# Turning the heads and the norm with transposing DMAs instead of TensorE in an attention block

**Profiler page.** The page is one execution under the profiler, slowest core; times in us unless marked ns, Lnnn a source line. Parts: engine busy times, 40 slices in busy tenths (PEclk is TensorE's granted clock), DMA queues, the critical chain, the costliest instruction groups (busy, mean ns, idle before and its releaser), DMA issues. The chain is left out here.

```text
span 2021.4 us, 47884 instructions
## 1 busy us (share of the span) xinstructions
PE 1732.0 (86%) x14452; PEld 1210.5 (60%) x14453; DVE 1384.5 (68%) x3426; ACT 1135.5 (56%) x3896; POOL 1127.4 (56%) x1108
## 2 busy tenths in 40 slices
PE   4999999999999999999999965788994999699910
PEld 2667666766766776676676644454553777466600
DVE  5787788778778777878877744666664666566623
ACT  4777777777777777777777744333431444233400
POOL 4666666766666666676667610354652000777666
PEclk8999999999999999999999975899997999899955
DMA  4000000000000000000000036524333333455544
GB/s 122 12 6 12 16 16 5 10 16 5 10 16 16 5 10 16 5 10 16 8 7 10 6 90 136 193 95 167 109 127 108 121 120 114 131 178 179 175 134 129
DMA packets 114439, 134.44 MB, mean 67 GB/s; under 512 B 12348, under 2 KB 103629, under 8 KB 114381
## 3 DMA queue, kind: packets, MB, share of 16 engines
q1 hardware_dynamic: 99789, 94.88, 15.8%
q0 software_dynamic: 13440, 37.77, 6.0%
q10 hardware_dynamic: 1152, 1.05, 0.2%
HBM read 74.93 MB, written 58.72 MB: 66 GB/s over the span
## 5 line engine op out<-in xcount | busy, mean ns | idle before, releaser
L260 POOL TENSOR_TENSOR probs<-probs,inverse 128x512 f32<-128x512 f32 x384 | 393.9, 1040 | 210.1 <-DVE inverse L505 210.1
L337 ACT ACTIVATE probs<-scores,bias 128x128 f32<-128x128 f32 (+1 forms) x1024 | 418.6, 417 | 12.5
L499 DVE TENSOR_REDUCE negmax<-scores 128x2 f32<-128x512 f32 (+1 forms) x384 | 260.8, 683 | 109.6 <-PE scores L713 107.2
L246 POOL TENSOR_TENSOR rotated<-products 128x320 f32<-128x320 f32 x256 | 218.9, 876 | 73.9 <-DVE products L481 73.9
L253 POOL TENSOR_TENSOR stacked<-rotated,stacked 128x640 f16<-128x640 f32 x128 | 181.2, 1416 | 104.1 <-DVE stacked L487 104.1
L713 PE MATMUL scores<-k_t,q_t 128*128 128x128 f16 (+1 forms) x2048 | 229.9, 246 | 0.0
L724 PE MATMUL ring<-ident,probs 128*128 128x128 f32 x1536 | 217.7, 276 | 11.7 <-DVE pt L509 8.9
L481 DVE TENSOR_TENSOR products<-proj,table 128x640 f32<-128x640 f32 x256 | 196.7, 808 | 31.9 <-PE proj L676 31.3
L724 PEld LDWEIGHTS ring<-ident,probs 128*128 128x128 f32 x1536 | 166.8, 141 | 76.5 <-issue 44.9
L736 PE MATMUL heads_out<-pt,values 128*64 128x512 f32 x768 | 193.0, 609 | 16.8 <-DVE o_lo L524 12.1
L1077 POOL DMA_INDIRECT rows_scratch<-rows,placeu x128 | 132.9, 1038 | 132.4 <-DVE placeu L1247 93.9
(11 more groups left out here) (217 smaller groups left out, 3662.8 us busy)
## 6 DMA issues: line engine op xcount, KB each, us to landing
e_x_in<-rows_scratch SPq DMA_DIRECT2D x160, 128.0 KB, 2.0
hidden_scratch<-e_y SPq DMA_DIRECT2D x160, 128.0 KB, 1.8
rows_scratch<-zeros SPq DMA_DIRECT2D x56, 128.0 KB
gu<-_ffn_expert_gate_up_dram SPq DMA_DIRECT2D x16, 352.0 KB
x_in<-in_L_attn_x_dram SPq DMA_DIRECT2D x16, 256.0 KB, 3.0
x_res<-in_L_attn_x_dram SPq DMA_DIRECT2D x16, 256.0 KB, 2.8
x_scratch<-x_out SPq DMA_DIRECT2D x16, 256.0 KB, 2.2
x<-x_scratch SPq DMA_DIRECT2D x8, 512.0 KB, 5.2
```

The lines of the kernel that those rows point to most:

```text
L246: pool.tensor_tensor(out[:, :, a], halves[:, 0, :, a], halves[:, 1, :, 1 - a], ALU.add).then_inc(s_rot, 1)
L260: pool.tensor_tensor(pr, pr, inverse[:, u, 0:heads].unsqueeze(2).broadcast_to([P, heads, keys]), ALU.mult).then_inc(s_norm, 1)
L337: last = act.activation(probs[:, u, h * keys:(h + 1) * keys], scores[u % 3][:, h * keys:(h + 1) * keys], ACT.Exp, bias=bias[:, u, h:h + 1] ...
L499: dve.tensor_reduce(negmax[:, u, 0:heads], scores[u % 3][:, :].rearrange("p (h k) -> p h k", k=keys), AX.X, ALU.max, negate=True).then_inc ...
```

**Old kernel.**

| what | before |
|---|---|
| time, median of 3 runs (lowest, highest) | 2019.19 us (2018.03, 2021.58) |
| time of the profiled execution, and its span | 2023.11 us, 2021.4 us |
| TensorE busy over the span | 1732.0 us (86%) |
| TensorE busy, 500 to 1100 us | 584.65 of 600 us, granted clock 1.00 |
| VectorE, ScalarE, GpSimd busy, 500 to 1100 us | 472.83, 445.32, 409.99 of 600 us |
| DMA engines' busy share, 500 to 1100 us | 0.04, moving 11 GB/s |

**Computes.**

```python
x = _layernorm(x, axis=-1)
q = (x @ Wq).reshape(B, T, HQ, DH).transpose(0, 2, 1, 3)
kv = (x @ Wkv).reshape(B, T, 2, HK, DH)
k = jnp.repeat(kv[:, :, 0].transpose(0, 2, 1, 3), g, axis=1)
v = jnp.repeat(kv[:, :, 1].transpose(0, 2, 1, 3), g, axis=1)
q = q * cos + _rotate_half(q) * sin
k = k * cos + _rotate_half(k) * sin
scores = jnp.einsum('bhqd,bhkd->bhqk', q, k) * DH ** (-0.5)
scores = jnp.where(causal, -jnp.inf, scores)
attn = jax.nn.softmax(scores, axis=-1)
out = jnp.einsum('bhqk,bhkd->bhqd', attn, v)
return out.transpose(0, 2, 1, 3).reshape(B, T, HQ * DH) @ Wo
```

**Change tried.** TensorE's transposes of the heads and of the norm go away, and so do their copies out of PSUM. The sync engine's queue issues DMAs that transpose from SBUF to SBUF: one for each row tile of a step (twelve blocks of 128x128 fp16, 384 KB) from `stacked` to one tile `heads_t`, and one per sequence (eight blocks, 256 KB) from `xn_parts` to `xn_t`. The heads of step `p + 2` are turned as soon as they are there, in two buffers for even and odd steps; before, they were turned at the start of the next step. `xn_t` has two buffers for even and odd sequences. The ring of PSUM banks now holds the probabilities only. The scores read their keys from `heads_t` as one or two runs of 128 elements. Some semaphores are merged, and the sync engine's list and TensorE's loop are laid out for pairs of sequences or unrolled.

```diff
-        xn_hi, xn_lo = sb("xn_hi", [P, TT, D], fp16), sb("xn_lo", [P, TT, D], fp16)
-        xn_t = sb("xn_t", [P, TT, 2, DB, P], fp16)
+        xn_parts = sb("xn_parts", [P, TT, 2, D], fp16)
+        xn_t = sb("xn_t", [P, 2, TT, 2, DB, P], fp16)
-        q_t = sb("q_t", [P, 2, TT, QS, P], fp16)
-        k_t = sb("k_t", [P, 2, 2, KVS, TT, P], fp16)
+        heads_t = sb("heads_t", [P, 2, TT, RH + KVS, P], fp16)
...
+            def turn_xn(b):
+                sp.wait_ge(s_xn_lo, b + 1)
+                if b >= 2:
+                    sp.wait_ge(s_proj, per_step(b - 1, 0, TT, 0))
+                sp.dma_start_transpose(xn_t[:, b % 2].rearrange("p t s c n -> p (t s c) n"),
+                                       xn_parts[:].rearrange("p t s d -> p (t s d)")).then_inc(s_xn_t, 16)
+            def turn_heads(b, p, t):
+                sp.wait_ge(s_lo, per_step(b, p, TT, t + 1))
+                sp.wait_ge(s_swap, per_step(b, p, TT, t + 1))
+                if t == 0 and not (isinstance(b, int) and b == 0 and p < 2):
+                    sp.wait_ge(s_scores, per_step(b, p - 1, UNITS, 0))
+                sp.dma_start_transpose(heads_t[:, p % 2, t], stacked[:, t].rearrange("p h s d -> p (h s d)"))\
+                    .then_inc(s_heads_t[t], 16)
+            def sequence(b):
+                for p in range(STEPS):
+                    more = b + 1 < n_seq
+                    if p == 0 and b:
+                        store(b - 1)
+                    if p == 1 and b + 2 < n_seq:
+                        load_next(b + 1)
+                    if p == 1 and more:
+                        load_residual(b + 1)
+                    if p + 2 < STEPS or more:
+                        turn_heads(b, p + 2, 0)
+                    if p == LN_STEP and more:
+                        turn_xn(b + 1)
+                    if p + 2 < STEPS or more:
+                        turn_heads(b, p + 2, 1)
...
             def high_parts(b, p, t):
                 dve.wait_ge(s_rot, per_step(b, p, 2 * TT, 2 * t + 2))
+                if not (isinstance(b, int) and b == 0 and p == 0):
+                    dve.wait_ge(s_heads_t[t], per_step(b, p, 16, 0))
...
             def score(b, p, u):
-                if u == 0:
-                    emptied(pe, b, p - 1, ("T0", "T1", "T2"))
+                if u in (0, 2):
+                    pe.wait_ge(s_heads_t[t], per_step(b, p, 16, 16))
...
-                        last = pe.matmul(out[:, i * keys:(i + 1) * keys], q_t[:, p % 2, t, j * G + h0 + i],
-                                         k_t[:, p % 2, a, j].rearrange("p t n -> p (t n)")[:, 0:keys],
+                        last = pe.matmul(out[:, i * keys:(i + 1) * keys].rearrange("p (t n) -> p t n", n=P),
+                                         heads_t[:, p % 2, t, j * G + h0 + i],
+                                         heads_t[:, p % 2, 0:keys // P, QS + KVS * a + j], start=False, stop=i == heads - 1 and a == 1, skip_group_check=True)
...
-                if one:
-                    head_transposes(b, p, 0)
                 prob_transposes(b, p, 0)
                 if two:
-                    project(b, p + 2, 0, True)
+                    project(b, p + 2, 0, True, odd)
                 score(b, p, 5)
-                if one:
-                    head_transposes(b, p, 1)
-                    head_transposes(b, p, 2)
```

More of the change, by code:

```diff
@@ L103, in attention_block @@
         s_x, s_res, s_stored = sem("s_x"), sem("s_res"), sem("s_stored")
-        s_stat, s_moments, s_rstd = sem("s_stat"), sem("s_moments"), sem("s_rstd")
-        s_eps, s_rough = sem("s_eps"), sem("s_rough")
-        s_x1_stat, s_x1_pair = sem("s_x1_stat"), sem("s_x1_pair")
+        s_moments, s_norm_link, s_rough = sem("s_moments"), sem("s_norm_link"), sem("s_rough")
+        s_x1_link = sem("s_x1_link")
         s_passed = sem("s_passed")
@@ L110, in attention_block @@
         s_rot, s_hi, s_lo, s_swap = sem("s_rot"), sem("s_hi"), sem("s_lo"), sem("s_swap")
+        s_xn_t, s_heads_t = sem("s_xn_t"), [sem("s_heads_t0"), sem("s_heads_t1")]
         s_full = [sem("s_full0"), sem("s_full1")]
@@ L124, in attention_block, with ring_use, filled, emptied @@
         LN_STEP = 1
[L126 to L153, removed]
+        NORM_LINKS = TT + 4
+        def ring_use(b, p, u):
+            return u % 2, b * (STEPS * UNITS // 2) + (p * (UNITS // 2) + u // 2 + 1)
+        def filled(eng, b, p, u):
+            bank, n = ring_use(b, p, u)
             eng.wait_ge(s_full[bank], n)
             return ring[bank], s_free[bank]
-        def emptied(eng, b, p, names):
+        def emptied(eng, b, p, units):
             last = {}
-            for name in names:
-                bank, n = ring_use(b, p, name)
+            for u in units:
+                bank, n = ring_use(b, p, u)
                 last[bank] = n
@@ L164, in emptied, with previous_ring_use @@
                 eng.wait_ge(s_free[bank], n)
-        def previous_ring_use(pe, b, p, name):
-            bank, n = ring_use(b, p, name)
+        def previous_ring_use(pe, b, p, u):
+            bank, n = ring_use(b, p, u)
             if not isinstance(n, int) or n > 1:
@@ L212, in store @@
                 sp.dma_start(x1_dram[b].rearrange("(t p) d -> p t d", p=P), x_out[:]).then_inc(s_stored, 16)
+            def turn_xn(b):
[26 more added lines that the diff above has]
+                        turn_heads(b, p + 2, 1)
+            turn_xn(0)
             if n_seq > 1:
                 load_next(0)
[L216 to L223, removed]
+            for p in range(2):
+                for t in range(TT):
+                    turn_heads(0, p, t)
+            for b in range(n_seq):
+                sequence(b)
             store(n_seq - 1)
@@ L228, in _ @@
         def _(pool):
-            pool.memset(eps[:], EPS).then_inc(s_eps, 1)
+            pool.memset(eps[:], EPS).then_inc(s_const, 1)
             for m in (ident32, ident16, identb, causal):
                 pool.memset(m[:], 0.0).then_inc(s_const, 1)
-            pool.wait_ge(s_const, 4)
+            pool.wait_ge(s_const, 5)
             for m in (ident32, ident16, identb):
@@ L304, in high_xn @@
                 act.wait_ge(s_xn, b + 1)
-                act.activation(xn_hi[:], xn[:], ACT.Copy, scale=X_SCALE).then_inc(s_xn_hi, 1)
+                if not (isinstance(b, int) and b == 0):
+                    act.wait_ge(s_xn_t, b * 16)
+                act.activation(xn_parts[:, :, 0], xn[:], ACT.Copy, scale=X_SCALE).then_inc(s_xn_hi, 1)
             act.preload_act_table_set("natural_log_exp_and_others")
-            act.wait_ge(s_eps, 1)
+            act.wait_ge(s_const, 1)
             rough_rstd(0)
@@ L341, in exps @@
                 last.then_inc(s_exp, 1)
[L343 to L346, removed]
             def copy_p0(b, p, u):
-                bank, free = filled(act, b, p, f"P{u}")
+                bank, free = filled(act, b, p, u)
                 act.activation(pt0[:, u].rearrange("p g n -> p (g n)"), bank[:, :], ACT.Copy).then_inc(free, 1)
@@ L371, in step @@
                 copy_p0(b, p, 0)
-                if one:
-                    copy_k_t(b, p)
                 if p == 1 and not last:
@@ L385, in step @@
                 copy_p1(b, p, 3)
-                if p == LN_STEP and not last:
-                    copy_ln(b, p, 0)
                 if two:
@@ L392, in step @@
                 copy_p1(b, p, 5)
-                if p == LN_STEP and not last:
-                    copy_ln(b, p, 1)
                 if one:
@@ L400, in step @@
                     exps(b, p + 1, 4)
-            for t in range(TT):
-                copy_ln(0, -1, t)
             for k in range(1, STEPS):
@@ L411, in _ @@
             copy_values(0, 1, 0)
-            copy_k_t(0, -1)
             copy_values(0, 1, 1)
@@ L427, in norm_moments @@
                 for t in range(TT):
-                    dve.bn_stats(stats[:, t], x_in[:, t]).then_inc(s_stat, 1)
-                dve.wait_ge(s_stat, TT * b + TT)
+                    dve.bn_stats(stats[:, t], x_in[:, t]).then_inc(s_norm_link, 1)
+                dve.wait_ge(s_norm_link, NORM_LINKS * b + TT)
                 dve.sem_inc(s_passed, 1)
@@ L436, in norm_apply @@
                 dve.wait_ge(s_rough, 2 * b + 2)
-                dve.tensor_tensor(correction[:], rough[:], rough[:], ALU.mult).then_inc(s_rstd, 1)
-                dve.wait_ge(s_rstd, 4 * b + 1)
+                dve.tensor_tensor(correction[:], rough[:], rough[:], ALU.mult).then_inc(s_norm_link, 1)
+                dve.wait_ge(s_norm_link, NORM_LINKS * b + TT + 1)
                 dve.scalar_tensor_tensor(correction[:], moments[:, :, 1], EPS, correction[:], ALU.add,
[L440 to L445, removed]
+                                         ALU.mult).then_inc(s_norm_link, 1)
+                dve.wait_ge(s_norm_link, NORM_LINKS * b + TT + 2)
+                dve.tensor_scalar(correction[:], correction[:], -0.5, 1.5, ALU.mult, ALU.add).then_inc(s_norm_link, 1)
```

(78 more changed lines are left out.)

**Effect.** The kernel now needs 1.8% more time.

The changed kernel took 2056.28 us (median of 4 runs, 2054.19 to 2062.03) beside 2020.38 us for the kernel before: a ratio of 1.018, with a 95% interval of 1.0154 to 1.0207. It is 36 us slower, where 80 us faster was forecast.

The account below looks back on a forecast made before the run. TensorE was taken to bound attention. Of 93 us of transposes removed, 10 us were to become softmax waits and 3 us be lost at the start, leaving 80 us gained: 1939 us, range 1910 to 2000 us.

Parts of the forecast that it names:

- TensorE bounds the attention stage, so what leaves it shortens the time: Attention, 500 to 1100 us: TensorE busy 584.65 of 600 us, other three engines at or under 79%; most removed time is gained.
- The transposes hold TensorE for 93 us in all: TensorE: 24 transposes per step, 1.35 us, make 86 us over 64 steps; the norm's eight per sequence add 7 us.
- the heads have 6.6 us of room: Attention: from keys ready at 602.3 us to scores reading them, 7.9 us, or 6.6 us once the transposes between are gone.
- mean room of some 8 us per turn: DMA queue: as a whole it was said to have some 8 us for each turn.
- 3 us are lost at the start, where the first heads wait for a DMA: Kernel start: first heads now wait for a DMA, a loss of 3 us.
- 384 KB turn in about 3.3 us: DMA queue: one 384 KB turn of heads lands in 3.3 us, estimated from the plain 256 KB store's 2.2 us.
- the rival: far slower: DMA queue: transposing at 10 us a turn makes steps 20 us, not 17.9, ending near 2150 us; chance of slower 0.18.
- 10 us turn into waits on the softmax chain: Attention: of the 93 us taken off TensorE, perhaps 10 us come back as waits on the softmax chain.

**Why the prediction was wrong.**

The main cause of the measured outcome: the DMA that turns the next sequence's norm stands behind the heads' DMA on the sync engine's in-order list, and is issued 8.7 us after its data is ready, just as TensorE comes to need it. TensorE then stands 3.5 to 4.5 us once per sequence, 57.7 us in all, and runs at half the clock for some us behind 14 of the 15 stops. With that one DMA moved ahead on the list, and no other edit, the kernel went from 2056.3 to 1969.4 us, from 1.8% slower to 2.6% faster than before.

Step by step:

- *TensorE bounds the attention stage, so what leaves it shortens the time.* Right. With the norm's DMA moved ahead, a sequence takes 67.6 us (seven periods between that DMA's issues span 472.9 us) instead of 71.5 before (seven periods between the starts of the norm's low half span 500.25 us).
- *The transposes hold TensorE for 93 us in all.* Right within 10%. Busy time per sequence was 584.65 of 600 us, 69.6 us of 71.5; with the norm's DMA moved ahead it is 571.40 of 600 us, 64.3 us of 67.6; 16 times the 5.3 us between them is 85 us.
- *The turns lie off the path, because the heads have 6.6 us of room.* This is the step that failed. The room was worked out for the heads alone and was there: with heads turned by DMA and the norm by TensorE the kernel took 1971.5 us, and TensorE waited for no DMA between 500 and 1100 us. The norm's turn was only counted as transposes saved, and the queue was judged by its mean room of some 8 us per turn, not by the order of its list. The norm's times were never set beside each other. In the changed kernel its data is ready at 600.3 us, its DMA may go out only after one whose keys are ready at 607.3 us, and TensorE needs it at 609.0 us: the DMA whose data was ready first stood behind one whose data came later. Before the change nothing of this could be seen in the trace, since that list held only loads and a store; it was to be read from the order of the calls in the diff and from the timeline of VectorE.
- *A stop of TensorE costs its length.* Not said, but assumed in the 10 us given for new waits. The 15 waits sum to 57.7 us, the edit that removed them gave back 86.9. Over the 4 us behind 14 of them the granted clock was 0.50 to 0.67, and at 0.50 the 512-column matmul took 0.63 us instead of 0.38; TensorE's busy time per sequence was 66.3 us with the stops and 64.3 without, 29 us in 15 sequences. Behind one stop, of 3.50 us, the matmuls kept full speed, while one of 3.49 us was followed by 4 us at 0.50. The Trainium skill, "TensorE: Matmul & The Clock Gate", in "HAM oscillation — how this bites in real kernels", tells of the same course: waits for a DMA inside a loop make the clock fall again and again. The trace agrees in 14 of the 15 cases.
- *3 us are lost at the start, where the first heads wait for a DMA.* Mis-sized, and looked for in the wrong DMA. The first projection began 11.8 us later, for the first norm's turn, behind 16 loads on the list and their bytes in the DMA engines. With the norm's DMA moved ahead inside the loop and, beyond that, the first norm's turn issued at 8.5 us instead of 15.5, ahead of 12 of those loads, the kernel took 1958.1 us, 11.3 less. The Trainium skill, "DMA: Bandwidth & Descriptors", in "Two DMAs through the same engine are not ordered", states that the descriptors of one queue of a DMA engine start in order; the turn that landed after 10.6 us behind the loads, and after 3.6 us in the median, agrees.
- *384 KB turn in about 3.3 us, and the rival: far slower.* 3.9 us, so 0.6 us too little, and of no weight. The rival named, 10 us a turn with the queue as the limit, did not come about; the kernel was slower for another reason.
- *10 us turn into waits on the softmax chain.* Too small in size, and mostly of another kind. Idle time of TensorE per sequence was 1.8 us before and is 3.2 us with the norm's DMA moved ahead, 22 us in 16 sequences. From 500 to 1100 us its waits for the copies of the turned probabilities grew only from 4.8 to 6.2 us. Of the growth of 13.3 us in those 600, 9.7 have no releaser in the profile: 4 waits of up to 2.2 us, about one for each two sequences, as often as TensorE's loop now goes round, and 8 of 0.2 us. That fits a cost of the longer loop, but it was not tried.

The sum, then: 98 us lost to the two places of the norm's DMA on the list (86.9 and 11.3), against some 62 us gained by all the rest, the difference between them: 36 us slower. With the heads turned by DMA and the norm left to TensorE, the gain was 51 us.

**What to carry to other kernels.**

When a DMA is added to a queue that an engine issues in order, work out for each one three times, not one: when its data is ready, when the list comes to it (the latest of all waits ahead of it), and when it is read; put them on the list by the order in which their data gets ready. A transfer with much room of its own loses it all behind a neighbour that waits. And when TensorE sets the time, look at its granted clock behind every stop: here the 57.7 us of stops cost 86.9.

**What the runs showed of the hardware that was not expected.**

- Transposing DMAs between SBUF buffers took more of the DMA engines than the plain ones. 384 KB landed in 3.9 us and 256 KB in 3.0 to 3.6 us (medians), where the plain 256 KB store took 2.1 and the plain 256 KB loads 2.7 and 3.0. The queue's packets grew by 217,600 for 54.5 MB more, 250 bytes each. From 60 to 1100 us they took 3.5% of the 16 engines' time for 11.3 MB before, about 310 GB/s while busy, and 31.5% for 58.7 MB after, so about 163 GB/s for what was added; from 611 to 612 us all 16 engines were busy at 181 GB/s. The Trainium skill, "Advanced Engine Details and Errata", in "X-Bar Transpose (TRN2)", says that transposing DMAs are as fast as regular ones and gives 350 to 400 GB/s; this trace does not agree, and the measurement decides.
- A transposing DMA kept the sync engine's queue busy for 1.2 to 1.7 us at most of its issues, and for 5.47 us behind a backlog of loads, where the first plain loads took 0.45 us and the eight of the output weights 1.1 us each.
- VectorE's 128x512 subtraction that makes the norm's low half took 1.42 us into the joint tile inside the loop, and 0.68 us into a tile of its own before; the very first one, with the joint tile, took 0.69 us. Why was left open.
